# Gated cross-attention with a feed-forward: probabilities turned by VectorE in 32 by 32 blocks, values as tiles of 32 rows and 64 columns

**Trace summary.** How to read it: one execution, slowest core, us unless ns; L and a number is a source line. 1 busy time by engine, 2 the same in 40 slices (tenths; PEclk the granted TensorE clock), 3 DMA queues, 4 the chain that set the end, 5 groups by cost and what they waited for, 6 DMA issues and landing times.

```text
span 703.2 us, 14864 instructions
## 1 busy us (share of the span) xinstructions
PE 692.1 (98%) x5753; PEld 501.0 (71%) x5753; DVE 485.2 (69%) x923; ACT 297.7 (42%) x491; POOL 248.9 (35%) x247
## 2 busy tenths in 40 slices
PE   8999999999999999999999999999999999999996
PEld 7977777677767777777767777667777677666665
DVE  4945767686667766686767775687767774478674
ACT  7534454543345433542435433543435442444411
POOL 2112434244432443344433433344333432344122
PEclk9999999999999999999999999999999999999999
DMA  7973332110131003100131003100120002100211
GB/s 225 322 240 101 100 104 70 56 25 10 55 116 40 10 1 128 54 24 9 54 111 41 7 2 123 59 24 9 54 84 9 0 9 70 70 1 2 75 45 61
DMA packets 29259, 45.69 MB, mean 65 GB/s; under 512 B 10641, under 2 KB 10657, under 8 KB 29225
## 3 DMA queue, kind: packets, MB, share of 16 engines
q1 hardware_dynamic: 28933, 44.87, 18.9%
q0 software_dynamic: 288, 0.35, 0.3%
q10 hardware_dynamic: 4, 0.00, 0.0%
HBM read 31.77 MB, written 13.43 MB: 64 GB/s over the span
## 4 chain that ended last, share of the span: by engine, by line
PE 89%; DVE 5%; POOL 2%; ACT 2%; DMA 1%; issue 1%; SPq 0%; DVEq 0%; ACTq 0%
PE ps L504 23%; PE ps L506 21%; PE ps L505 21%; PE ps L610 8%; PE ps L568 6%; PE ps L577 5%; PE ps L510 3%; PE ps L583 2%; DMA ctx_in<-in_ctx 1%; DVE row L1021 1%; DVE z_nmr L1043 1%; POOL prob L1237 1%; DVE z_stat L1026 1%; ACT zn L817 1%; POOL row L1207 1%
## 5 line engine op out<-in xcount | busy, mean ns | idle before, releaser
L1237 POOL TENSOR_TENSOR prob<-prob,s_top 128x624 f32<-128x624 f32 x63 | 77.7, 1233 | 176.4 <-DVE s_top L1112 176.4
L1059 DVE TENSOR_TENSOR prob<-ps,mask_bias 128x312 f32<-128x312 f32 x128 | 55.7, 477 | 111.8 <-PE ps L568 111.2
L845 ACT ACTIVATE o_hi<-ps 128x512 fp32r<-128x512 f32 x64 | 38.3, 598 | 181.1 <-PE ps L610 181.1
L504 PE MATMUL ps<-xt_hi,wq_hi 128*128 (+1 forms) x256 | 105.7, 413 | 0.1
L504 PE MATMUL ps<-wo_hi,o_hi 128*128 128x512 f32 x256 | 105.0, 410 | 0.0
L505 PE MATMUL ps<-wo_hi,o_lo 128*128 128x512 f32 x256 | 100.9, 394 | 0.0
L506 PE MATMUL ps<-wo_lo,o_hi 128*128 128x512 f32 x256 | 100.9, 394 | 0.0
L506 PE MATMUL ps<-xt_lo,wq_hi 128*128 (+1 forms) x256 | 100.2, 391 | 0.0
L505 PE MATMUL ps<-xt_hi,wq_lo 128*128 (+1 forms) x256 | 100.0, 391 | 0.0
L1248 POOL TENSOR_TENSOR prob<-prob,s_rcp 128x624 f32<-128x624 f32 x63 | 81.8, 1298 | 34.6 <-DVE s_rcp L1069 34.6
L828 ACT ACTIVATE prob<-prob 128x624 f32<-128x624 f32 x64 | 46.5, 726 | 63.1 <-POOL prob L1237 61.6
(11 more groups left out here) (115 smaller groups left out, 1211.2 us busy)
## 6 DMA issues: line engine op xcount, KB each, us to landing
xin<-in_x SPq DMA_DIRECT2D x32, 256.0 KB, 3.0
x_res<-in_x SPq DMA_DIRECT2D x8, 1024.0 KB, 5.1
out<-row SPq DMA_DIRECT2D x28, 256.0 KB, 2.4
stage<-in_L_xattn_Wkv SPq DMA_DIRECT2D x6, 512.0 KB, 5.9
k_dram<-k_st SPq DMA_DIRECT2D x8, 308.0 KB, 5.5
k_sb<-k_dram SPq DMA_DIRECT2D x16, 154.0 KB, 2.6
v_sb<-v_dram SPq DMA_DIRECT2D x16, 154.0 KB
stage<-in_L_xattn_Wq SPq DMA_DIRECT2D x4, 512.0 KB, 6.5
```

The source lines that it names most:

```text
L504: pe.matmul(out_ap, a_hi, b_hi, start=(first and n == 0), stop=False)
L845: act.activation(output_of(b, u, 2)[0], ps[:, value_bank(b, u), :], ACT.Copy).then_inc(s_o_hi, 1)
L1059: dve.tensor_tensor(prob[:, u % 2, TT * e:TT * (e + 1), :], psum_scores(e), mask_bias[:, bass.ds(b, 1), :].to_broadcast([P, TT, JN]), ALU. ...
L1237: pool.tensor_tensor(prob[:, i, :, :], prob[:, i, :, :], spread(s_top[:]), ALU.subtract)\
```

**Old kernel.**

| | before |
|---|---|
| median time | 704.13 us |
| profiled execution: time, span | 705.0 us, 703.2 us |
| granted TensorE clock, mean | 0.998 |
| TensorE busy | 692.1 us (98%) |
| VectorE busy | 485.2 us (69%) |
| ScalarE busy | 297.7 us (42%) |
| GpSimd busy | 248.9 us (35%) |
| chain that ended last | TensorE 89%, VectorE 5%, GpSimd 2%, ScalarE 2% |

**Reference program.**

```python
q = layernorm(x, g_norm) @ Wq;  k, v = split(context @ Wkv)      # 16 heads of 64
k, v = [null_k; k], [null_v; v]                                   # 77 + 1 keys
attn = softmax(where(mask, (q * s) @ (k * s).T, -max))            # s = 64 ** -0.25
x = x + tanh(g_xattn) * layernorm((attn @ v) @ Wout, g_out)
e = argmax(log_softmax(logits) - log(-log(u)))
x = x + tanh(g_ffn) * (layernorm(x) @ W[e] + b[e])
```

**Patch.** The probabilities of a head are padded from 78 to 96 columns. VectorE turns them with one instruction per unit, which transposes every block of 32 by 32 in place of its position: partition quarter q of the result holds keys in its rows for the 32 tokens of quarter q of every token tile. The values are kept four times, once per partition quarter, as three blocks of 32 keys (32, 32 and 14). The product with the values becomes 24 matmuls per unit: 3 key blocks by 4 quarters by 2 heads, each with 32 rows, 64 columns and 128 tokens, into the last 128 columns of four PSUM banks. ScalarE's copies of the turned probabilities are gone. ScalarE takes over the normalisation of x; GpSimd takes over the product of mean and reciprocal deviation. The slot order is new: the turning of x and z stands at the head of the slot, the product with the values in the middle of the output projection, and masking one slot later.

```diff
+        v_sb = sb("v_sb", [P, KB3, INNER])
...
-        prob = sb("prob", [P, 2, 2 * TT, JN])
-        p_t = sb("p_t", [JN, 2, N])
+        prob = sb("prob", [P, 2, 2 * TT, JP])
+        p_t = sb("p_t", [P, 2 * TT, KB3, SQ])
...
+                whole = v_dram[bass.ds(b * J, (KB3 - 1) * SQ), cols].rearrange("(k j) c -> j k c", j=SQ)
+                short = v_dram[bass.ds(b * J + (KB3 - 1) * SQ, LAST - 1), cols]
+                for r in range(0, P, SQ):
+                    sp.dma_start(v_sb[r:r + SQ, 0:KB3 - 1, cols], whole).then_inc(s_v_in[h], 16)
+                    sp.dma_start(v_sb[r:r + LAST - 1, KB3 - 1, cols], short).then_inc(s_v_in[h], 16)
...
-            def turn_prob(b, u, i):
-
-                for r in range(2):
-                    rows = slice(DH * r, DH * (r + 1))
-                    mm = pe.transpose(ps[0:JN, prob_bank(b, u, r), DH * i:DH * (i + 1)],
-                                      prob[rows, u % 2, i, :], ident[rows, DH * r:DH * (r + 1)])
-                    if i == 2 * TT - 1:
-                        mm.then_inc(s_pt_mm, 1)
...
-            def weigh_values(b, u):
-
-                g = b * NU + u
+            def weigh_values(vu):
+
+                for k in range(KB3):
+                    for q in range(P // SQ):
+                        rows = slice(SQ * q, SQ * q + (LAST if k == KB3 - 1 else SQ))
+                        for e in range(2):
+                            cols = slice(vu * P + e * DH, vu * P + (e + 1) * DH)
+                            mm = pe.matmul(ps[DH * e:DH * (e + 1), SCORE + q, TAIL:N], v_sb[rows, k, cols],
+                                           p_t[rows, TT * e:TT * (e + 1), k, :], start=(k == 0), stop=(k == KB3 - 1))
+                mm.then_inc(s_pv_mm, 1)
...
+            def project(u, t, terms=(0, 1, 2)):
+
                 yu = (u - 3) % NU
-                o = output_of(b, u, 3)
-                for t in tiles:
-                    if yu == 0 and not (isinstance(b, int) and b == 0):
-                        when(pe, s_y, TT * (b - 1) + t + 1)
-                    toks = slice(t * P, (t + 1) * P)
-                    three(ps[:, t, :], [(o[0][:, toks], o[1][:, toks], wo_hi[:, yu, :], wo_lo[:, yu, :])],
-                          yu == 0, yu == NU - 1).then_inc(s_y_mm, 1)
-
-            def out_ready(b, u):
-
-                g = b * NU + u
-                when(pe, s_o_lo, g - 2)
-                if (u - 3) % 2 == 0 and not (isinstance(b, int) and b > 1):
-                    pe.wait_ge(s_w_lo, W_O + (u - 3) % NU // 2 + 1)
-
-            def cross_free(b, u):
-
-                if u and x_tile(b, u - 1) is not None:
-                    pe.wait_ge(s_xt_lo, TT * (b + 1) + x_tile(b, u - 1) + 1)
-                if u and z_tile(b, u - 1) is not None:
-                    when(pe, s_zt_lo, TT * (b - 1) + z_tile(b, u - 1) + 1)
-                if u == 0 and not (isinstance(b, int) and b < 2):
-                    when(pe, s_zt_lo, TT * (b - 1))
+                hi, lo = output_of(u, 3)
+                toks = slice(t * P, (t + 1) * P)
+                pairs = [(hi[:, toks], wo_hi[:, yu, :]), (lo[:, toks], wo_hi[:, yu, :]), (hi[:, toks], wo_lo[:, yu, :])]
+                for n in terms:
+                    mm = pe.matmul(ps[:, t, :], *pairs[n], start=(yu == 0 and n == 0), stop=(yu == NU - 1 and n == 2))
+                    if n == 2:
+                        mm.then_inc(s_y_mm, 1)
...
-                xt, zt, ff = x_tile(b, u), z_tile(b, u), ff_tile(b, u)
+                xt, zt, ff = cross_x(b, u), cross_z(b, u), ff_tile(b, u)
+                if xt is not None:
+                    turn_x(b + 1, xt, CROSS)
+                if zt is not None:
+                    turn_z(*zt, CROSS)
                 if u == 0:
                     when(pe, s_xt_lo, TT * (b + 1))
-                if not (isinstance(b, int) and g == 0):
-                    when(pe, s_masked, 2 * g - 1)
                 par = b % 2
                 cols = slice(u * P, (u + 1) * P)
                 three(ps[:, WORK, :], [(wq_hi[:, c, cols], wq_lo[:, c, cols], xt_hi[:, par, c, :], xt_lo[:, par, c, :])
-                                       for c in range(DC - 1)], True, False)
-                if pv:
-                    when(pe, s_prob, g - 1)
-                    when(pe, s_o_lo, g - 2)
-                    cross_free(b, u)
-                three(ps[:, WORK, :], [(wq_hi[:, c, cols], wq_lo[:, c, cols], xt_hi[:, par, c, :], xt_lo[:, par, c, :])
-                                       for c in range(DC - 1, DC)], False, True).then_inc(s_q_mm, 1)
+                                       for c in range(DC)], True, True).then_inc(s_q_mm, 1)
                 late = V_LATE.get(u, ()) if isinstance(b, int) and b == 0 else ()
                 if late:
                     if u != 1:
                         pe.wait_ge(s_v_act, 2 + u // 2)
                         pe.wait_ge(s_v_dve, 2 + u // 2)
                     values(late[0], (late[0] - 4) % 4)
+                if ff:
+                    if not (isinstance(b, int) and b > 1):
+                        pe.wait_ge(s_w_lo, W_END)
+                    feed_forward(*ff, CROSS)
+                if yv:
+                    if (u - 3) % 2 == 0 and not (isinstance(b, int) and b > 1):
+                        pe.wait_ge(s_w_lo, W_O + (u - 3) % NU // 2 + 1)
+                    rows_free(b, u, 0)
+                    project(u, 0)
+                    rows_free(b, u, 1)
+
                 if pv:
-                    for i in range(2 * TT):
-                        turn_prob(b, u, i)
+                    when(pe, s_masked, 2 * g)
+                    when(pe, s_pt, g - 1)
+                    when(pe, s_q, g + 1)
+                    values_ready(b, u)
+                    if ff:
+                        when(pe, s_res, TT * (ff[0] - 1) + ff[1] + 1)
+                    elif zt is not None:
+                        when(pe, s_zt_lo, TT * (zt[0] - 1) + zt[1] + 1)
+                    if xt is not None:
+                        when(pe, s_xt_lo, TT * (b + 1) + xt + 1)
+                    if yv:
+                        project(u, 1, (0,))
+                    else:
+                        full_product()
+                    weigh_values(vu)
+                if yv:
+                    project(u, 1, (1, 2))
+                    rows_free(b, u, 2)
+                    project(u, 2)
+                    rows_free(b, u, 3)
+                    project(u, 3, (0, 1))
+
+                when(pe, s_q, g + 1)
                 when(pe, s_masked, 2 * g)
-                if ff:
-                    if u == HALF + 1 and not (isinstance(b, int) and b > 1):
-                        pe.wait_ge(s_w_lo, W_END)
-                    feed_forward(*ff, SCORE)
-                if yv:
-                    out_ready(b, u)
-                    project(b, u, range(TT - 1))
-
                 if u % HALF == 0:
                     when(pe, s_k_in[u // HALF], 16 * (b + 1))
                     if isinstance(b, int) and b == 0:
                         pe.wait_ge(s_null, 2)
-                when(pe, s_q, g + 1)
-                if ff:
-                    when(pe, s_res, TT * (ff[0] - 1) + ff[1] + 1)
+                if pv:
+                    when(pe, s_o_lo, g - 1)
                 if yv:
-                    project(b, u, [TT - 1])
+                    project(u, 3, (2,))
                 else:
-                    pe.matmul(ps[:, SCORE, 0:N], xt_hi[:, 1, 0, 0:P], xt_hi[:, 1, 0, :], start=True, stop=True)
+                    full_product()
                 scores(u)
                 if late:
                     values(late[1], (late[1] - 4) % 4)
-                if pv:
-                    weigh_values(b, u)
-                if xt is not None:
-                    turn_x(b + 1, xt, CROSS)
-                if zt is not None:
-                    turn_z(b, zt, CROSS)
...
-            def prob_out(b, u):
-
-                g = b * NU + u
-                when(act, s_pv_mm, g - 2)
-                for e in range(2):
-                    when(act, s_pt_mm, 2 * (g - 2) + e + 1)
-                    act.activation(p_t.rearrange("j e (t r n) -> j r (e t) n", r=2, n=DH)[:, e],
-                                   ps[0:JN, prob_bank(b, u, e), :].rearrange("j (i n) -> j i n", n=DH),
-                                   ACT.Copy).then_inc(s_pt, 1)
+                act.activation(prob[:, i, :, 0:JN], prob[:, i, :, 0:JN], ACT.Exp).then_inc(s_exp, 1)
+
+            def x_norm(b, t):
+                when(act, s_x_nmr, TT * (b - 1) + t + 1)
+                act.activation(xin[:, t, :], xin[:, t, :], ACT.Identity, bias=x_nmr[:, t:t + 1],
+                               scale=x_rstd[:, t:t + 1]).then_inc(s_xn, 1)
 
             def attended_hi(b, u):
                 g = b * NU + u
-                if not last_unit(b, u, 2):
-                    when(act, s_y_mm, TT * (g - 2))
+                when(act, s_y_mm, TT * (g - 3))
                 when(act, s_pv_mm, g - 1)
```

(242 more changed lines are left out.)

140 lines of the change are left out of this document (57 added, 83 removed).

**Outcome.** The edit cost 2.4% of the run time.

The changed kernel took 720.54 us (median of four executions, 719.2 to 723.39) beside 703.76 us for the kernel before: a ratio of 1.0245, with a 95% interval of 1.0208 to 1.0282. It is slower by about 17 us. The profiled execution has a span of 721.3 us, against 703.2 us before.

What follows compares the result with a forecast made beforehand. TensorE, busy 75.00 of 75 us mid-run, was taken as the bound. 704 - 36 (transposes) + 16 (waits), with the value product as zero, gave 684 us; the forecast said 682 us, range 665 to 702 us.

Steps and rivals of the forecast that it cites:

- The value product: TensorE's product with the values, per slot: 48 records at 22 ns take 1.05 us, against 1.08 us before; counted as zero.
- the rival: The value product's 48 records issue at 36 ns: 1.71 us, 0.63 us more per slot, near 724 us; slower: chance 0.17.
- The transposes: Sixteen transposes leave TensorE, saving 0.57 us of a slot, 36 us over 64 slots.
- VectorE's turning: Turning 768 elements on VectorE takes about 1.0 us and fits its free time, since it loses other work.
- The waits inside the slot: New waits of TensorE within each slot add 0.25 us per slot on average, 16 us in all.
- The high and low parts leaving PSUM: Before a slot's scores: copy and subtraction take 1.42 us, seven projection products cover 1.69 us, barely enough.

**Why the prediction was wrong.**

**The main cause: TensorE's jump back to the head of its loop, 20 us.** TensorE runs the batches 2 to 6 in a loop, and the body of this loop grew from 688 to 912 matmul records. The changed kernel's four slots that hold the jump back last 16.05 to 17.29 us, against 11.58 for the slot at the same place in the straight code before the loop: 20.2 us in all. 13.7 us of this is TensorE issuing nothing. The rest goes with the granted clock, which stands at 0.50 behind the gap, so that up to a dozen products start 0.43 us apart and not 0.23. With TensorE's loop written out as straight code and nothing else changed, the kernel took 700.25 us and not 720.54, 0.6% faster than the 704.0 us of the kernel before. The same edit in the kernel before left it at 704.27 us. With the loop kept but the body cut from 912 to 784 records, the stall was gone; with the body of the kernel before raised from 688 to 944 by doing the scores twice, the stall came up there too, 12.3 us in all. So the stall hangs on the loop and on the number of instructions in its body, not on a wait that the change put in.

**That it is an instruction fetch** is shown by the instruction queue. That this queue feeds TensorE follows from the straight code: written out on TensorE alone, the kernel before went from 24 packets to 46. From 255 to 575 us, a stretch that holds all four jumps of each kernel with a loop, the two kernels without a stall (688 and 784 records) have no packet of this queue at all, so their body stayed at hand. The changed kernel (912) and the kernel before with the scores doubled (944) have these rows (packets, MB, share) in the same stretch, in this order:

```profile
q8 instruction: 34, 0.56, 0.8%
...
q8 instruction: 33, 0.54, 0.7%
```

The changed kernel as straight code has 29 there, so each pass through the loop fetched the body anew. One packet also begins inside each of the four gaps of the changed kernel. This is the row for 266 to 267 us, in the gap from 266.11 to 269.66 us:

```profile
q8 instruction: 1, 0.02, 8.2%
```

These four packets begin at 266.8, 351.1, 434.4 and 518.2 us, and TensorE starts again 2.5 to 2.9 us later. In the kernel with the scores doubled a packet begins some 0.9 us before each gap (near 269.0 us for the gap at 269.94), and TensorE starts again 2.8 to 3.2 us after it. So the gaps there are shorter: the fetch begins while TensorE still has work. What the engine does between the packet's end, about a microsecond after its start, and its next matmul is not shown, nor at which size between 784 and 912 records a body no longer stays.

The Trainium skill, "Runtime: NRT & Kernel Launch", section "Instruction fetch mechanics", says that a taken branch whose target is not in the current window of two pages of 256 instructions makes the engine wait for a DMA of the target page, and gives TensorE's instruction memory room for 2,048 instructions. That a jump can wait for such a fetch agrees with the packets in the gaps. A window of two pages does not agree: with one weight load to each matmul, bodies of 1,376 and 1,568 such instructions jumped back without a gap, and here the measurement decides. The room of 2,048 is bracketed only loosely: the body of 1,824 stalled, and the waits and register instructions beside these records are not counted.

**The step that failed.** The prediction summed what leaves TensorE, what comes in and the waits within a slot: 704 - 36 + 16 = 684 us. It took the 24 small matmuls by what they cost to issue and counted them as zero; it had no term for what 28 more matmul records per unit do to the size of the loop's body. That term is the 20 us above, and it is the difference between faster and slower: without the jump the kernel comes to 700 us. The sum was also too low by the 16 us from 684 to 700. By the slots of the straight code, some 9 us of these lie in the first batch (6.1 us longer, where 2.6 us shorter was forecast) and some 6 us in the batches 2 to 6, where the waits within a slot are larger than forecast.

**The value product: right, and the rival wrong.** The forecast was that 48 records at the scores' 22 ns each take as long as the four records they replace. Measured, from the product's start to the next row's: 0.92 us, against 1.01 us before. Standing in the middle of the output projection it comes with 0.17 us ahead and 0.11 us behind it above the usual 0.23 us between two products, so it costs some 0.2 us a slot more than before, all told. The way to be slower that the prediction named, 36 ns a record or 1.71 us, did not happen: the kernel did become slower, near the 724 us named for it, but for another reason.

**The transposes: right.** They cost 0.57 us of a slot, with another 0.2 us in the starts around them (405.55 to 405.87 and 406.44 to 406.78 where 0.23 is usual), and are gone; this 0.2 us offsets that of the value product. VectorE's turning takes 0.97 us, against the 1.0 us forecast, and is hidden except at the start of the run.

**The waits inside the slot: right in kind, too small.** The forecast was 0.25 us a slot on average; the straight code gives some 0.4 us, worked out at the end of this paragraph. In feed-forward slots of the changed kernel the wait for VectorE's addition is the main one. The rows of one such slot:

```profile
417.48 0.69 DVE L1074 TENSOR_TENSOR row<-ps,row 128x512 f32<-128x512 f32 x1 [0.40 <-PE ps L524]
417.66 0.39 PE L635 MATMUL ps<-wo_lo,o_hi 128*128 128x512 f32 x1
...
418.32 0.47 PE L635 MATMUL ps<-wo_hi,o_hi 128*128 128x512 f32 x1 [0.27 <-DVE row L1074]
...
418.72 0.99 PE L613 MATMUL ps<-p_t,v_sb 32*64 32x128 f32 x48
...
419.64 0.50 PE L635 MATMUL ps<-wo_hi,o_lo 128*128 128x512 f32 x1
```

From 417.66 to 418.32 is 0.66 us where 0.23 is usual: 0.43 us of waiting until the addition ends at 418.17. In other slots the copy of the queries by ScalarE is what TensorE waits for there, with 0.4 to 0.55 us in the same measure. The high and low parts leaving PSUM, which the prediction put first, cost 0.2 us in some slots and nothing in most. A feed-forward slot therefore became 0.2 us shorter and a whole batch in straight code 1.3 us (78.7 against 80.0), where the forecast of 0.57 less 0.25 us for each of eight slots gives 2.6 us. The 1.3 us are what 0.57 less 0.4 us gives.

**The first batch: not forecast, 6.6 us.** Its third and fourth slots last 12.45 and 13.41 us, against 8.81 and 10.47 before, and this stays with the loop written out. The rows of the third:

```profile
62.48 0.99 PE L613 MATMUL ps<-p_t,v_sb 32*64 32x128 f32 x48
...
63.52 0.59 ACT L855 ACTIVATE o_hi<-ps 128x512 fp32r<-128x512 f32 x1
...
65.64 0.68 DVE L1106 TENSOR_TENSOR o_lo<-ps,o_hi 128x512 fp32r<-128x512 f32 x1
...
66.47 0.47 PE L626 MATMUL ps<-xt_hi 128*128 128x512 f32 x1 [3.00 <-DVE o_lo L1106]
...
66.87 1.32 PE L586 MATMUL ps<-k_sb,q_sb 64*64 64x78 f32 x32
```

The first unit has no output projection yet that could cover the way of its values out of PSUM. TensorE waits 3.00 us for VectorE's subtraction, which stands behind sums and statistics in VectorE's list and starts 1.53 us after the copy it needs has ended; then the scores take 1.32 us in place of 0.77, at a granted clock of 0.59 from 66.5 to 68.5 us. In the fourth slot the first products still start 0.43 us apart, and TensorE waits 1.10 us for VectorE's turning and 0.73 us for the subtraction. The forecast took the middle of the run for the whole. No run here isolates this part; it is read from the trace. The second batch is 4.1 us shorter (75.98 against 80.08), because its feed-forward tiles now lag one slot further and one of them falls out of it; 3.0 us of this returns in the first slot of the last batch, which takes over a tile and lasts 11.20 us against 8.20.

**What to carry to other kernels.**

When a change replaces few large matmuls by many small ones inside a loop, count the instructions of the loop's body on that engine, not only their issue time, and compare the slots with the jump against their neighbours; a gap put down to "issue" at the head of the loop, with packets on an instruction queue that keep coming while the loop runs, is the sign. Writing the loop out on that one engine is a cheap test, and here also a cure. And a schedule that fits in the steady state must be read once more for its first slots, where the work that was to cover a wait is not there yet.

**What the runs showed of the hardware.**

- A jump back on TensorE costs nothing that a slot shows with 688 or 784 matmul records in the body (11.4 and 11.3 us, no gap) and 2.2 to 5.7 us with 944 or 912. The straight code of 912 records per batch ran through without such gaps.
- Over four jumps the instruction queue moved no packet for a body of 688 or 784 records, and 33 or 34 packets of 16 KB for one of 944 or 912. TensorE started again 2.5 to 3.2 us after the packet at the jump began.
- A stall of 3.55 us on TensorE was followed by a granted clock of 0.50 in the next 5 us, that is 1.2 GHz; one of 1.95 us, in the kernel before with a larger body, was followed by products at the usual distance, while the next jump of that kernel, with a gap of 2.3 us, was followed by a clock of 0.74. In the changed kernel the jumps cost almost half as much again as their idle time (20.2 us for 13.7 us).
- Eight tiles of 32 rows and 64 columns, four partition quarters by two heads, issue a record every 19 ns (48 in 0.92 us), no slower than the 64 by 64 tiles of the scores (32 in 0.70 us, 22 ns).
